# Bias row first, odd rows of the upsampling on VectorE, last Gram product ahead of the last tap

## Chip, cores and metric

One Trainium2 chip, one of its cores. The metric is the time of one execution in device microseconds, as a median over runs. The engines are TensorE (PE in the rows), VectorE (DVE), ScalarE (ACT), GpSimd (POOL) and SyncE (SP), which issues the transfers.

## What is computed

Two layers on x of 4 x 256 x 64 x 64 in float32.

```python
# layer 0
q, k, v = wq @ xf + bq, wk @ xf + bk, wv @ xf + bv        # 32, 32 and 256 channels, 4096 pixels
attn = softmax(einsum('bdi,bdj->bij', q, k), axis=-1)
x = einsum('bcj,bij->bci', v, attn) + x
# layer 1, on x1 = x[:, :128] and x2 = x[:, 128:]
q_l, k_l, v_l = (conv3x3(x1, w) * BNS for w in (wq, wk, wv))
q_h = spectral_transform(x2) * BNS                        # 2x2 mean, 1x1 convs around an rfft2
k_h, v_h = (conv3x3(x2, w, stride=2) * BNS for w in (wk2, wv2))
attn_h = upsample2x_align(channel_attn(q_h, k_h, v_h))    # 8 heads of 16 channels
attn_l = channel_attn(q_l, k_l, v_l)
out = conv1x1(concat([attn_h, attn_l]), w_out) + b_out
```

The upsampling is bilinear with aligned corners, 32 x 32 to 64 x 64. Each 3x3 convolution has a bias.

## The kernel before

The kernel runs one image after the other in a loop on every engine; the order on each engine is written out by hand and held together by semaphores. Every float32 product is made of three matmuls: high by high, high by low and low by high part (`three`, L338 to L340), where ScalarE mostly writes the high part and VectorE the low part by a subtraction (the helper `sub`, whose line is L962 in the rows).

The stages of an image, with their times in image 0, are these. From 24.7 to about 80 us the projection: eight chunks of 512 pixels, cast by GpSimd (`x_hi`, L1375) or ScalarE (L731), their low part made by VectorE, then multiplied (`project`, L378 to L383 and the value rows). Then the attention of layer 0 until about 630 us (L350, L357, L426 to L428). Then the convolutions of layer 1 in transformed tiles ("units") with the spectral steps between them. Then the tail: half-size convolutions for the key and value of x2 (`half_conv`), Gram products, the small softmax chain, folding the softmax result into the output weights (`fold_weights`, L590), the upsampling and the output matmuls. In the last image the tail runs from about 2864 to 2934 us.

At the start SP loads the weights, image chunks, constants (`cst`) and only after the last chunk the bias row `brow` (L301), 1 KB each into two partitions. VectorE's program at the start is: clear `maxcol`, split the weights (waits for ScalarE's cast), scale five bias columns (L1266, waits for the constants), clear `sel` and `bias_qk`, wait for the bias row, six small steps on it (L1273 to L1277 and a subtraction), and then the loop over images, which begins with the split of the first two chunks.

In the tail, VectorE does the softmax chain in five steps (`chain`), with ScalarE doing a square root, an exponential (each needs its own function table) and a copy. The upsampling works in four quarters q. `up_across(b, q)` makes the rows twice as wide: a difference (L1217), a copy of the edges (L1218), two products (L1220, L1221) and two sums (L1223, L1225), all on 7 to 9 rows. `up_down(b, q)` makes twice as many rows: a difference of adjacent rows (L1236), an edge copy in quarters 0 and 3, a product for the even rows (L1244) and a sum (L1246). GpSimd makes the odd rows: a product (L1563) and a sum (L1566), which wait for VectorE's difference, and VectorE's next `up_down` waits for them. When both are there, ScalarE makes the high part of the quarter (`up_high`, L941) and VectorE the low part (`up_lo_quarter`), and TensorE starts the outputs of that quarter, which ScalarE evacuates (L953) and SP stores. ScalarE's `up_high` of quarter q + 1 stands in its queue behind the first evacuation of quarter q. SP issues the next image's first two chunks once the low part of quarter 1 is done.

TensorE's order in the tail is: value taps 2 to 5 of the second half, Gram product with `H2[0]`, taps 6 to 8 (done: `cv_ps`), one low output, Gram product with `H2[1]` (done: `g_ps`, which starts the second softmax chain), outputs, `fold_weights(b, 1)`, and then per quarter the upsampled outputs. ScalarE evacuates the value bank (`evac`, L721) as soon as the taps are done; TensorE's fourth low output goes to the same bank and waits for that.

Of the kernel before, what the change touches and what calls it, by code (L numbers as in the profile page):

```python
# [21 lines left out]
ALU = mybir.AluOpType  # L22
ACT = mybir.ActivationFunctionType
# [76 lines left out]
def build(nc, x, weights, weights2, consts, brow, d_store, out):  # L100
    ctx = ExitStack()
    with ctx:
# [85 lines left out]
        w_in, c_in, w_hi, w_lo, prep = (sem(n) for n in ("w_in", "c_in", "w_hi", "w_lo", "prep"))  # L188
# [16 lines left out]
        up_d, up_rest, up_h, up_l = sem("up_d"), sem("up_rest"), sem("up_h"), sem("up_l")  # L205
# [7 lines left out]
        UP_STEPS = 10  # L213
# [51 lines left out]
        def _(sp):  # L265
            sp.dma_start(stage[:, 0:W_L], weights[:, 0:W_L]).then_inc(w_in, 16)
            for s in range(2):
                sp.sem_inc(x_in[s], 16)
            for s in range(4):
                sp.sem_inc(out_dma[s], 16)  # L270
            def load(b, c2):

                for s in range(2):
# [22 lines left out]
            load(0, 0)  # L296
            sp.dma_start(cst[:, :], consts).then_inc(c_in, 16)
            with sp.Fori(1, NCH // 2) as c2:
                load(0, c2)
            for r in (0, 32):  # L300
                sp.dma_start(stage[r:r + 1, W_L:W_L + GW], brow).then_inc(b_in, 16)  # L301
# [33 lines left out]
        def _(pe):  # L335
# [261 lines left out]
            pe.wait_ge(c_in, 16)  # L597
            pe.wait_ge(prep, 1)
            apart(pe)
            with pe.Fori(0, B) as b:  # L600
# [9 lines left out]
                for qt in range(QT):  # L610
                    first_maxima(b, NCH // 2, 0, qt)
                maxima_rows(b * NCH, b * M_PER_IMAGE + NT)
# [65 lines left out]
                half_conv(ps[:, V_BANKS[1], :], value_w, 1, range(6, 9)).then_inc(cv_ps, 1)  # L678
# [11 lines left out]
                output(0, 0, True)  # L690
                pe.wait_ge(t_l, b * 20 + 20)
                gram(H2[1], L2[1], False, True).then_inc(g_ps, 1)
                for s in (1, 2):
                    output(0, s, True)
# [19 lines left out]
        def _(act):  # L714
# [162 lines left out]
            act.wait_ge(prep, 2)  # L877
            with act.Fori(0, B) as b:
# [59 lines left out]
                def up_high(i):  # L938
                    act.wait_ge(up_d, 1 + b * (4 * UP_STEPS) + (i + 1) * UP_STEPS)
                    act.wait_ge(up_rest, b * 8 + 2 * i + 2)  # L940
# [19 lines left out]
        def _(dve):  # L960
# [243 lines left out]

            def up_across(b, q):
# [4 lines left out]
                v, dx = v_hw[:, r0:r1], d_x(n)  # L1210
                e0 = 1 + (b * 4 + q) * UP_STEPS
# [9 lines left out]
                dve.tensor_tensor(wide_o[:, r0:r1, 0:K], dx, row(odd, n), ALU.mult).then_inc(up_d, 1)  # L1221
                dve.wait_ge(up_d, e0 + 3)
# [428 lines left out]
```

## Time and profile before

| | us |
|---|---|
| median of 3 runs (lowest, highest) | 2936.04 (2934.8, 2938.92) |
| the profiled execution's own time | 2935.83 |
| its span, first to last instruction | 2934.0 |
| TensorE busy | 2846.8 (97%) |
| VectorE busy | 2098.2 (72%) |
| ScalarE busy | 1551.4 (53%) |
| GpSimd busy | 584.5 (20%) |
| mean granted clock of TensorE | 0.991 of full speed |

The rows further down come from that one execution. All times are counted from the start of the span. A matmul's row lasts longer than its distance to the next, since matmuls overlap. Idle time of TensorE, and time at the lower clock, is what the other engines and transfers cost.

### The profile page before, as it was taken

How to read it: one execution, taken by the hardware profiler on the slowest of the kernel's cores; microseconds unless marked ns; L12 is line 12 of the kernel's file. 1: busy time of each engine (PE TensorE's matmuls, PEld its weight loads, DVE VectorE, ACT ScalarE, POOL GpSimd, SP SyncE). 2: the span in 40 equal slices, each digit the busy share in tenths (PEclk: the TensorE clock that was granted, in tenths of full speed). 3: DMA queues.
4: the chain of work that ended last, by engine and by line, in shares of the span. 5: the costliest groups of instructions: out<-in, count | busy, mean ns of one | idle time of the engine just before them, and what ended most of it. 6: DMA issues, size and time to landing. Idle time of an engine off the chain costs nothing.

```text
span 2934.0 us, 58917 instructions
## 1 busy us (share of the span) xinstructions
PE 2846.8 (97%) x20372; PEld 2654.8 (90%) x20372; DVE 2098.2 (72%) x3563; ACT 1551.4 (53%) x2770; POOL 584.5 (20%) x770
## 2 busy tenths in 40 slices
PE   6999999999899999999989999999998999999998
PEld 5899999998699999999779999999977999999997
DVE  5777777686767777768777777776867777776676
ACT  4555555634555555553455555555345555555534
POOL 2245001460300000236130000023512000011351
PEclk9999999999999999999999999999999999999999
DMA  2200000100300000010020000001012000000101
GB/s 76 80 12 8 0 0 0 56 2 4 113 1 0 0 0 0 0 56 1 30 87 1 0 0 0 0 0 56 1 48 70 1 0 0 0 0 0 56 1 58
DMA packets 22783, 60.05 MB, mean 20 GB/s; under 512 B 1890, under 2 KB 4196, under 8 KB 21348
## 3 DMA queue, kind: packets, MB, share of 16 engines
q1 hardware_dynamic: 22628, 58.14, 5.7%
q8 instruction: 78, 1.28, 0.2%
q14 instruction: 77, 0.63, 0.1%
HBM read 37.36 MB, written 20.77 MB: 20 GB/s over the span
## 4 chain that ended last, share of the span: by engine, by line
PE 88%; DVE 5%; issue 4%; DMA 1%; ACT 1%; DVEq 0%; POOL 0%; SPq 0%; ACTq 0%; POOLq 0%
PE ps L426 17%; PE ps L428 17%; PE ps L427 16%; PE ps L350 8%; PE ps L357 7%; PE ps L338 7%; PE ps L340 6%; PE ps L339 6%; DVE mx L992 1%; PE ps L468 1%; PE ps L344 1%; PE ps L363 1%; DMA out<-stage 1%; DVE vlo L962 1%; DMA image<-x 1%
## 5 line engine op out<-in xcount | busy, mean ns | idle before, releaser
L426 PE MATMUL ps<-vhi,ring 128*128 128x258 f32 x4096 | 1160.8, 283 | 0.7
L962 DVE TENSOR_TENSOR ring<-ps,ring 128x512 fp32r<-128x512 f32 x1084 | 740.1, 683 | 585.4 <-ACT ps L816 567.9
L428 PE MATMUL ps<-vhi,ring 128*128 128x258 f32 x4096 | 1157.4, 283 | 0.0
L427 PE MATMUL ps<-vlo,ring 128*128 128x256 f32 x4096 | 1153.2, 282 | 0.0
L815 ACT ACTIVATE ring<-ps 128x512 fp32r<-128x512 f32 x1024 | 613.9, 599 | 842.6 <-PE ps L350 842.6
L427 PEld LDWEIGHTS ps<-vlo,ring 128*128 128x128 f32 x4096 | 776.0, 189 | 44.7
L426 PEld LDWEIGHTS ps<-vhi,ring 128*128 128x128 f32 x4096 | 777.1, 190 | 36.3 <-DVE stage L1060 6.5
L428 PEld LDWEIGHTS ps<-vhi,ring 128*128 128x128 f32 x4096 | 776.6, 190 | 0.0
L816 ACT ACTIVATE ps<-ps 128x512 f32<-128x512 f32 x1024 | 608.6, 594 | 0.0
L986 DVE TENSOR_REDUCE mx<-ps 128x1 f32<-128x512 f32 x896 | 591.6, 681 | 1.2 <-PE ps L357 1.1
L350 PE MATMUL ps<-qk 128*128 (+1 forms) x1024 | 414.0, 405 | 8.8 <-DVE ring L962 6.2
L357 PE MATMUL ps<-qk,qmax 96*128 96x512 f32 x896 | 318.7, 396 | 0.0
L1381 POOL CAST qmax<-qk 96x512 fp32r (+1 forms) x28 | 17.1, 612 | 1380.9 <-PE ps L412 1355.6
L350 PEld LDWEIGHTS ps<-qk 128*128 128x128 f32 x1024 | 195.4, 191 | 22.8 <-DVE ring L962 9.1
L338 PE MATMUL ps<-whi,qk 128*128 128x256 f32 x576 | 168.9, 293 | 0.0
L340 PE MATMUL ps<-whi,qk 128*128 128x256 f32 x576 | 161.8, 281 | 0.0
L339 PE MATMUL ps<-wlo,qk 128*128 128x256 f32 x576 | 161.7, 281 | 0.0
L357 PEld LDWEIGHTS ps<-qk,qmax 96*128 96x128 f32 x896 | 154.2, 189 | 0.0
L338 PE MATMUL ps<-vhi 128*128 128x512 f32 (+1 forms) x240 | 99.5, 415 | 16.0 <-DVE vlo L962 16.0
L338 PEld LDWEIGHTS ps<-whi,qk 128*128 128x128 f32 x576 | 108.5, 188 | 4.5
L339 PEld LDWEIGHTS ps<-wlo,qk 128*128 128x128 f32 x576 | 108.6, 189 | 0.2
L340 PEld LDWEIGHTS ps<-whi,qk 128*128 128x128 f32 x576 | 108.4, 188 | 0.0
(232 smaller groups left out, 3963.2 us busy)
## 6 DMA issues: line engine op xcount, KB each, us to landing
image<-x SPq DMA_DIRECT2D x32, 512.0 KB, 4.5
out<-stage SPq DMA_DIRECT2D x64, 256.0 KB, 2.4
vhi<-d_store SPq DMA_DIRECT2D x4, 1952.0 KB, 8.4
vlo<-d_store SPq DMA_DIRECT2D x4, 1952.0 KB, 12.7
stage<-weights SPq DMA_DIRECT2D x4, 488.0 KB, 3.8
d_store<-whi SPq DMA_DIRECT2D x1, 1952.0 KB, 6.3
d_store<-wlo SPq DMA_DIRECT2D x1, 1952.0 KB, 12.4
stage<-weights SPq DMA_DIRECT2D x6, 288.0 KB, 2.9
```

The lines of the kernel that those rows point to most:

```text
L338: pe.matmul(o, w_hi_ap, x_hi_ap, start=start, stop=False)
L339: pe.matmul(o, w_hi_ap, x_lo_ap, start=False, stop=False)
L340: return pe.matmul(o, w_lo_ap, x_hi_ap, start=False, stop=stop)
L350: pe.matmul(ps[:, 4 + t % 2, :], k_st[:, t * P:(t + 1) * P], q_st[:, bass.ds(group * CHUNK, CHUNK)], start=True, stop=True).then_inc(s_rea ...
L357: pe.matmul(ps[:, 6 + i % 2, :], qmax[0:96, qt * P:(qt + 1) * P], k_st[0:96, jc * CHUNK:(jc + 1) * CHUNK], start=True, stop=True).then_inc ...
L426: pe.matmul(ps[:, qt, 0:VC], hi, vhi_t[:, t, :], start=(t == 0), stop=False)
L427: pe.matmul(ps[:, qt, 0:C], hi, vlo_t[:, t, :], start=False, stop=False)
L428: last = pe.matmul(ps[:, qt, 0:VC], lo, vhi_t[:, t, :], start=False, stop=(t == NT - 1))
L815: act.activation(prob[:, t % 4, 0, :], ps[:, 4 + t % 2, :], ACT.Exp)
L816: act.activation(ps[:, 4 + t % 2, :], ps[:, 4 + t % 2, :], ACT.Exp).then_inc(p_full, 1)
L962: return dve.tensor_tensor(o, a, f(b_), ALU.subtract)
L986: dve.tensor_reduce(mx_t[:, i // NCH, i % NCH:i % NCH + 1], ps[:, 6 + i % 2, :], AX.X, ALU.max).then_inc(m_free, 1)
```

## The change

Three things are moved. The two loads of the bias row come right behind the weights, and the constants come between the first two image chunks; VectorE works on the bias row before it splits the weights, and ScalarE scales the five bias columns with a copy of its own. TensorE's wait for the constants moves to its first transposes. GpSimd's loop over the quarters of the upsampling is gone, and VectorE makes the odd rows with two more operations per quarter. Last, the Gram product with `H2[1]` goes between taps 7 and 8, ScalarE's evacuation of the value bank behind the second chain's square root and the load of the exponential's table, and VectorE does the chain's step 3 between the two halves of the across part of quarter 1.

```diff
@@ sync
             sp.dma_start(stage[:, 0:W_L], weights[:, 0:W_L]).then_inc(w_in, 16)
+            for r in (0, 32):
+                sp.dma_start(stage[r:r + 1, W_L:W_L + GW], brow).then_inc(b_in, 16)
...
-            load(0, 0)
+            load(0, 0, (0,))
             sp.dma_start(cst[:, :], consts).then_inc(c_in, 16)
+            load(0, 0, (1,))
             with sp.Fori(1, NCH // 2) as c2:
                 load(0, c2)
-            for r in (0, 32):
-                sp.dma_start(stage[r:r + 1, W_L:W_L + GW], brow).then_inc(b_in, 16)
@@ tensor
             pe.wait_ge(w_lo, 1)
-            pe.wait_ge(c_in, 16)
             pe.wait_ge(prep, 1)
...
                     first_maxima(b, NCH // 2, 0, qt)
+                pe.wait_ge(c_in, 16)
                 maxima_rows(b * NCH, b * M_PER_IMAGE + NT)
...
-                half_conv(ps[:, V_BANKS[1], :], value_w, 1, range(6, 9)).then_inc(cv_ps, 1)
+                half_conv(ps[:, V_BANKS[1], :], value_w, 1, range(6, 8))
+                pe.wait_ge(t_l, b * 20 + 20)
+                gram(H2[1], L2[1], False, True).then_inc(g_ps, 1)
+                half_conv(ps[:, V_BANKS[1], :], value_w, 1, range(8, 9)).then_inc(cv_ps, 1)
...
                 pe.wait_ge(vl_l, b * 4 + 4)
-                output(0, 0, True)
-                pe.wait_ge(t_l, b * 20 + 20)
-                gram(H2[1], L2[1], False, True).then_inc(g_ps, 1)
-                for s in (1, 2):
+                for s in range(3):
                     output(0, s, True)
                 pe.wait_ge(cv_out, b * 4 + 4)
                 output(0, 3, True)
@@ scalar
             act.wait_ge(c_in, 16)
-            act.wait_ge(prep, 2)
+            act.activation(bscaled[:, :], cst[:, K_BIAS + BL:K_BIAS + BL + 5], ACT.Copy, scale=BNS).then_inc(bias_s, 1)
+            act.wait_ge(bias_s, 1)
...
                     act.wait_ge(up_d, 1 + b * (4 * UP_STEPS) + (i + 1) * UP_STEPS)
-                    act.wait_ge(up_rest, b * 8 + 2 * i + 2)
...
                 up_high(0)
-                evac(v_h[:, CHUNK:2 * CHUNK], V_BANKS[1], bscaled[:, 4:5], b * 4 + 4)
                 chain(b, 1, 0)
                 act.activation(stat[:, 7:8], ident[:, 0:1], ACT.Exp)
+                evac(v_h[:, CHUNK:2 * CHUNK], V_BANKS[1], bscaled[:, 4:5], b * 4 + 4)
                 chain(b, 1, 1)
@@ vector
-                if q:
-                    dve.wait_ge(up_rest, b * 8 + 2 * q)
...
                 dve.tensor_tensor(up_e[:, k0 + 1:k1 + 1, :], dy, col(even, k0, k1), ALU.mult).then_inc(up_d, 1)
+
+            def up_down_add(b, q):
+
+                k0, k1 = UP_K[q]
+                dy, e0 = d_y(k1 - k0), up_first(b, q)
+                dve.tensor_tensor(up_o[:, k0:k1, :], dy, col(odd, k0, k1), ALU.mult).then_inc(up_d, 1)
                 dve.wait_ge(up_d, e0 + 9)
                 dve.tensor_tensor(up_e[:, k0 + 1:k1 + 1, :], up_e[:, k0 + 1:k1 + 1, :], wide[:, k0 + 1:k1 + 1, :], ALU.add).then_inc(up_d, 1)
+                dve.wait_ge(up_d, e0 + 10)
+                dve.tensor_tensor(up_o[:, k0:k1, :], up_o[:, k0:k1, :], wide[:, k0:k1, :], ALU.add).then_inc(up_d, 1)
...
             dve.memset(maxcol[:, :], 0.0).then_inc(prep, 1)
-            dve.wait_ge(w_hi, 1)
-            sub(wlo[:, 0:W_L], stage[:, 0:W_L], whi[:, 0:W_L]).then_inc(w_lo, 1)
-            dve.wait_ge(c_in, 16)
-            dve.tensor_scalar(bscaled[:, :], cst[:, K_BIAS + BL:K_BIAS + BL + 5], BNS, None, ALU.mult).then_inc(prep, 1)
...
             sub(bias_qk[32:33, :], b_raw[32:33, :], bias_qk[32:33, :]).then_inc(b_set, 1)
+            dve.wait_ge(w_hi, 1)
+            sub(wlo[:, 0:W_L], stage[:, 0:W_L], whi[:, 0:W_L]).then_inc(w_lo, 1)
...
                 up_across(b, 1)
-                for step in (3, 4):
-                    chain(b, 1, step)
+                chain(b, 1, 3)
+                up_across_add(b, 1)
+                chain(b, 1, 4)
                 for q in range(1, 4):
                     up_down(b, q)
+                    up_down_add(b, q)
                     if q < 3:
                         up_across(b, q + 1)
+                        up_across_add(b, q + 1)
                     up_lo_quarter(b, q)
@@ gpsimd
-                pool.wait_ge(vl_l, b * 4 + 4)
-                apart(pool)
-                for q in range(4):
-                    k0, k1 = UP_K[q]
-                    pool.wait_ge(up_d, 1 + b * (4 * UP_STEPS) + q * UP_STEPS + 8)
-                    apart(pool)
-                    pool.tensor_tensor(up_o[:, k0:k1, :], d_y(k1 - k0), col(odd, k0, k1), ALU.mult).then_inc(up_rest, 1)
-                    pool.wait_ge(up_rest, b * 8 + 2 * q + 1)
-                    apart(pool)
-                    pool.tensor_tensor(up_o[:, k0:k1, :], up_o[:, k0:k1, :], wide[:, k0:k1, :], ALU.add).then_inc(up_rest, 1)
```

`up_across_add` holds the two sums that were the end of `up_across`; `up_first(b, q)` is the count of `up_d` from which a quarter starts, and a quarter now has 12 steps instead of 10.

## Rows read from the trace of the kernel before

**Rows 1.** The page, part 1: engine, busy us, share, instructions

```profile
PE 2846.8 (97%) x20372; PEld 2654.8 (90%) x20372; DVE 2098.2 (72%) x3563; ACT 1551.4 (53%) x2770; POOL 584.5 (20%) x770
```

**Rows 2.** Waits of PE, whole span: line waited for, us, times, longest

```profile
PE ps L378 <- DVE ring L962: 27.6, 3, 24.7
```

**Rows 3.** Timeline of the first 31 us: start, us, engine, line, operation [idle before]

```profile
5.02 0.96 DVE L962 TENSOR_TENSOR wlo<-stage,whi 128x768 fp32r<-128x768 f32 x1 [2.89 <-ACT whi L875]
6.02 11.99 SPq L276 DMA_DIRECT2D image<-x  x6
6.02 1.04 POOL L1375 CAST ring<-image 128x1024 fp32r<-128x1024 f32 x1 [5.57 <-DMA image<-x]
...
9.46 0.17 DVE L1266 TENSOR_SCALAR bscaled<-cst 128x5 f32<-128x5 f32 x1 [3.48 <-DMA cst<-consts]
...
18.22 0.64 SPq L301 DMA_DIRECT2D stage<-brow  x2
...
21.62 0.41 DVE L1273 MEMSET sel<- 1x128 f32 x2 [11.59 <-DMA stage<-brow]
...
23.45 2.36 DVE L962 TENSOR_TENSOR ring<-image,ring 128x1024 fp32r<-128x1024 f32 x2
...
24.74 0.80 PE L378 MATMUL ps<-ring,whi 128*128 128x512 f32 x1 [24.74 <-DVE ring L962]
...
30.73 0.40 PE L378 MATMUL ps<-ring,whi 128*128 128x512 f32 x1
```

**Rows 4.** Timeline of VectorE, last image's tail

```profile
2904.09 0.41 DVE L1217 TENSOR_TENSOR image<-image 128x248 f32<-128x248 f32 x1
...
2907.87 0.68 DVE L1236 TENSOR_TENSOR image<-image 128x512 f32<-128x512 f32 x1
2908.59 0.69 DVE L1244 TENSOR_TENSOR image<-image,cst 128x512 f32<-128x512 f32 x1
2909.32 1.42 DVE L1246 TENSOR_TENSOR image<-image 128x512 f32<-128x512 f32 x1
2910.77 1.40 DVE L1217 TENSOR_TENSOR image<-image 128x248 f32<-128x248 f32 x1
```

**Rows 5.** Timeline of GpSimd, last image's tail

```profile
2908.74 1.45 POOL L1563 TENSOR_TENSOR image<-image,cst 128x512 f32<-128x512 f32 x1 [15.94 <-DVE image L1236]
2910.36 1.53 POOL L1566 TENSOR_TENSOR image<-image 128x512 f32<-128x512 f32 x1 [0.18 <-POOL image L1563]
```

**Rows 6.** Timeline of TensorE, last image's tail

```profile
2900.43 0.28 PE L338 MATMUL ps<-vhi 128*128 128x256 f32 x1
...
2901.83 0.39 PE L338 MATMUL ps<-qk,qmax 128*128 128x512 f32 x1
...
2906.38 0.70 PE L590 MATMUL ps<-cst,attn 128*128 128x256 f32 x2 [0.19 <-DVE attn L1200]
...
2914.79 0.50 PE L338 MATMUL ps<-vhi 128*128 128x512 f32 x1 [2.93 <-DVE vlo L962]
```

**Rows 7.** Windows: PE, PEld, DVE, ACT, POOL busy, clock, DMA, GB/s

```profile
2916.00:2920.00 4.00, 4.00 (x12) 3.10 (x12) 3.93 (x8) 1.82 (x3) 2.47 (x2) 0.57 0.37 134
803.00:814.00 11.00, 7.64 (x31) 6.30 (x31) 5.46 (x11) 4.27 (x8) 0.61 (x1) 0.53 0.00 0
```

**Rows 8.** Timeline of ScalarE, last image's tail

```profile
2899.93 0.69 ACT L721 ACTIVATE image<-ps,bscaled 128x512 f32<-128x512 f32 x1 [1.62 <-PE ps L340]
...
2902.90 1.28 ACT L946 ACT_TABLE_LOAD   x1
```

**Rows 9.** Timeline of TensorE, turn from image 1 to 2

```profile
1478.45 0.49 PE L378 MATMUL ps<-ring,whi 128*128 128x512 f32 x1 [1.34 <-DVE ring L962]
```

**Rows 10.** Timeline of ScalarE, turn from image 1 to 2

```profile
1471.55 1.06 ACT L941 ACTIVATE vhi<-image 128x1024 fp32r<-128x1024 f32 x1 [1.39 <-POOL image L1566]
...
1478.34 1.29 ACT L953 ACTIVATE stage<-ps,cst 128x512 f32<-128x512 f32 x2 [1.89 <-DMA out<-stage]
```

**Rows 11.** Line L276, image loads issued between 1461 and 1475 us

```profile
DMA to landing us min/median/max: 5.0/5.3/5.7
```

More of the change, by code:

```diff
@@ L185, in build @@
         SETS = ((0, 1, 2), (3, 4, 6))
-        w_in, c_in, w_hi, w_lo, prep = (sem(n) for n in ("w_in", "c_in", "w_hi", "w_lo", "prep"))
+        w_in, c_in, w_hi, w_lo, prep, bias_s = (sem(n) for n in ("w_in", "c_in", "w_hi", "w_lo", "prep", "bias_s"))
         dp_in, dp_hi, dp_lo, d_kept, u_in, u_f, u_hi, u_lo = (
@@ L204, in build @@
         sp_ps, sp_f, sp_hi, sp_lo, sp_z = (sem(n) for n in ("sp_ps", "sp_f", "sp_hi", "sp_lo", "sp_z"))
-        up_d, up_rest, up_h, up_l = sem("up_d"), sem("up_rest"), sem("up_h"), sem("up_l")
+        up_d, up_h, up_l = sem("up_d"), sem("up_h"), sem("up_l")
         a_dve, a_act = sem("a_dve"), sem("a_act")
@@ L210, in build @@
         out_dma = [sem(f"out_dma{i}") for i in range(4)]
-        UP_STEPS = 10
+        UP_STEPS = 12
         A_STEPS = 9
@@ L270, in _, with load @@
                 sp.sem_inc(out_dma[s], 16)
-            def load(b, c2):
-                for s in range(2):
+            def load(b, c2, parts=range(2)):
+                for s in parts:
                     sp.wait_ge(x_in[s], b * (16 * NCH // 2) + c2 * 16 + 16)
@@ L1203, in chain, with up_first @@
                     sub(fold[s][1], ps[:, 5, 2 * P:2 * P + C], fold[s][0]).then_inc(f_lo, 1)
+            def up_first(b, q):
+                return 1 + (b * 4 + q) * UP_STEPS
             def up_across(b, q):
@@ L1209, in up_across @@
                 n = r1 - r0
-                v, dx = v_hw[:, r0:r1], d_x(n)
-                e0 = 1 + (b * 4 + q) * UP_STEPS
+                v, dx, e0 = v_hw[:, r0:r1], d_x(n), up_first(b, q)
                 if q == 0:
@@ L1221, in up_across, with up_across_add @@
                 dve.tensor_tensor(wide_o[:, r0:r1, 0:K], dx, row(odd, n), ALU.mult).then_inc(up_d, 1)
+            def up_across_add(b, q):
+                r0, r1 = UP_ROWS[q]
+                v, e0 = v_hw[:, r0:r1], up_first(b, q)
                 dve.wait_ge(up_d, e0 + 3)
@@ L1230, in up_down @@
                 k0, k1 = UP_K[q]
-                dy = d_y(k1 - k0)
-                e0 = 1 + (b * 4 + q) * UP_STEPS
-                if q:
-                    dve.wait_ge(up_rest, b * 8 + 2 * q)
+                dy, e0 = d_y(k1 - k0), up_first(b, q)
                 dve.wait_ge(up_d, e0 + 6)
@@ L1244, in up_down @@
                 dve.tensor_tensor(up_e[:, k0 + 1:k1 + 1, :], dy, col(even, k0, k1), ALU.mult).then_inc(up_d, 1)
+            def up_down_add(b, q):
+                k0, k1 = UP_K[q]
+                dy, e0 = d_y(k1 - k0), up_first(b, q)
+                dve.tensor_tensor(up_o[:, k0:k1, :], dy, col(odd, k0, k1), ALU.mult).then_inc(up_d, 1)
                 dve.wait_ge(up_d, e0 + 9)
                 dve.tensor_tensor(up_e[:, k0 + 1:k1 + 1, :], up_e[:, k0 + 1:k1 + 1, :], wide[:, k0 + 1:k1 + 1, :], ALU.add).then_inc(up_d, 1)
+                dve.wait_ge(up_d, e0 + 10)
+                dve.tensor_tensor(up_o[:, k0:k1, :], up_o[:, k0:k1, :], wide[:, k0:k1, :], ALU.add).then_inc(up_d, 1)
             def up_lo_quarter(b, q):
@@ L1339, in _ @@
                 up_across(b, 0)
+                up_across_add(b, 0)
                 back(1)
@@ L1349, in _ @@
                 up_down(b, 0)
+                up_down_add(b, 0)
                 chain(b, 0, 4)
```

## The prediction, made before the changed kernel ran

> **What bounds the kernel now.** I read the page first. TensorE is busy for 97% of the span [rows 1], so a gain has to come from the 87 us in which it is not, or from matmuls that run at the lower clock. The list of waits tells where most of the 87 us are: 24.7 us stand before the first projection matmul [rows 2]. The timeline of the first 31 us then shows what stands in front of the first matmul. The weights are split by 6.0 us and the first image chunk is cast by 7.1 us, yet VectorE then stands for 11.6 us until the bias row lands at 21.6 us, because the row is loaded behind all eight image chunks (issued at 18.22) and VectorE waits for it in program order, ahead of the image split at 23.45 [rows 3]. That wait is the largest single item of the kernel. The timeline of VectorE in the last image shows the second place: the upsampling of a quarter. An operation of 128x248 takes 0.41 us at 2904.09 and 1.40 us at 2910.77, one of 128x512 takes 0.68 us at 2907.87 and 1.42 us at 2909.32 [rows 4]. Both long ones start while GpSimd runs its multiply or its add for the odd rows [rows 5]. TensorE stands 2.93 us for the low part of quarter 1 meanwhile [rows 6], and its granted clock falls behind that gap to 1.2 GHz for most of 2916 to 2920 (a mean of 0.57 [rows 7]); rows like it stand at 735, 1462 and 2189 us.
>
> **Part 1, the bias row first.** The row's two loads take 0.64 us to issue and land 2.8 us after the second [rows 3]; moved in front of the image they are issued at about 1.2 to 1.8 us and land near 4.6. VectorE's chain on the row lasts from 21.62 to 23.45, 1.83 us, so it ends at 6.4; the weight split behind it, 0.96 us, ends at 7.4. SP is later by 0.64 us for everything it issues after the row, so the first chunk is cast from 6.7 to 7.7 instead of 6.02 to 7.06. The weight split may meet this cast, at most 0.9 us. The image split starts at 7.8 and TensorE 1.29 us later (23.45 to 24.74), at 9.1. Shift: 24.74 - 9.1 = 15.6 us. The constants now stand ahead of the second chunk; the three transfers carry the same bytes, and the last of them landed at 9.46, so the second chunk lands at about 10.1, is cast by 11.2 and split by 12.4. TensorE asks for it one chunk (30.73 - 24.74 = 6.0 us) after its start, at 15.1, so this reordering is covered by 2.7 us. ScalarE's scaling of five bias columns, one small instruction, stands before its first projection work at 12; it waits for constants at about 9 and costs nothing. The six later chunks are issued in 12.0 us, one each 2.0 us, against 6.0 us of TensorE for each. Bounds: 14.7 (cast and split collide) to 16.2 us (row lands at 4.0).
>
> **Part 2, VectorE makes the odd rows.** GpSimd's two operations per quarter go. VectorE gets two more of 128x512. A dependent operation follows after 0.72 us (2907.87 to 2908.59). Independent ones overlap by about 0.09: the two image splits take 2.36 us, where one alone lets TensorE start after 1.29 [rows 3], so I count 0.69 - 0.09 = 0.60. Before, quarter 1 needs 2910.77 - 2907.87 = 2.90 us to the next quarter's first operation [rows 4]. After: 0.72 to the even product, 0.60 to the odd product, 0.60 to the even sum, 0.60 to the odd sum, 0.72 until that is complete: 3.24 us, 0.34 more. The next operation then takes 0.41 instead of 1.40 us, 0.99 less; what follows it up to the low part stays. Sum 0.34 - 0.99 = -0.65 us for quarter 1, and as much or nearly in each later one. Counted the other way, 1.2 us of added operations stand against stalls of 0.73 and 0.99. ScalarE's high part could start 3.2 us after the difference instead of behind GpSimd's sum (2910.36 + 1.53 = 2911.89 [rows 5], 4.0 us after it), so it isn't late next. The added operations of quarter 0 lie beside TensorE's half convolution, which needs the low parts behind them only at 2896, over 3 us later.
> The Trainium skill has a rule for this ("SBUF — State Buffer", "Who interferes with whom"): a VectorE instruction with two SBUF inputs and a GpSimd instruction that reads SBUF shut each other out for whole instructions. By that, the sum at 2909.32 waits until 2910.19 and ends at 2910.88, near the 2910.74 of the trace, so the trace agrees.
>
> **Part 3, Gram product ahead of the last tap.** The product is 12 matmuls, 2900.43 to 2901.83, and passes one tap and one output of three matmuls each. The 18 matmuls of six outputs lie between 2901.83 and the fold at 2906.38, whose own wait is 0.19 us [rows 6]: 0.24 us each, so the product is 1.45 us earlier and the attention chain behind it too, at 2900.6 for 2902.0. But the value tile's evacuation (0.69 us), formerly at 2899.93, now stands behind the chain's square root and the table load of 1.28 us [rows 8]: the chain reaches the load at 2901.4, the evacuation runs from 2902.84 to 2903.53. Behind it wait VectorE (first half of the across part of quarter 1, from 2903.56) and TensorE's fourth output, which needs that bank and would be reached at 2903.23: a new wait of 0.35 us. TensorE then reaches the fold at 2906.47, where it was at 2906.38 behind a wait of 0.19 us. The softmax's last step is ready at 2905.2, so TensorE decides. Net loss 0.1 us per image; bounds -0.2 and +0.5. The gain of 1.45 us is hidden by TensorE's outputs.
>
> **What arrives at the end.** In the last image the final outputs follow TensorE alone: 0.65 - 0.10 = 0.55 us earlier. The low-clock stretch costs 4 us x (1 - 0.57) = 1.7 us. The gap before it shrinks from 2.93 to 2.3 us; a gap of 1.3 us at an image turn (1478.45 [rows 9]) has no fall behind it, gaps of 2.9 us have one four times out of four. 2.3 lies between, so I take half, 0.8 us. Last image: 1.4 us.
> At the three turns ScalarE decides: its last evacuations of an image wait for output transfers (1478.34, 1.89 us [rows 10]), and these transfers follow the evacuations queued behind the high part of quarter 3. That high part waited for GpSimd until 1471.55 [rows 10]; with 0.55 to 0.65 us won in each of three quarters it could now start 1.9 us earlier. Against it stands GpSimd, which is now free: it casts the next image's two chunks as soon as they land, 5.0 to 5.7 us after their issue [rows 11], in the middle of VectorE's quarter 3 rather than after it. A cast is 1.04 us [rows 3], and GpSimd's work stalls that of VectorE [rows 4]. Two casts in the way: 0 to 2.1 us. I take 1.5, nearest to a full collision: 0.4 us per turn, 1.2 for three.
> By the same section of the Trainium skill both casts would block in full; that is rival A.
>
> **Sum.** 15.6 + 1.2 + 1.4 = 18.2 us off the profiled execution: span 2934.0, own time 2935.83, 0.2 us below the median of 2936.04. 2935.83 - 18.2 = 2917.6, against the median 2917.8. Forecast **2917.6**.
>
> **Rivals.** (A) The early casts take all of the turns: VectorE's quarter 3 is late by 2.1 us, and output transfers slip by 0.2 us a turn. 15.6 + 1.4 - 0.6 = 16.4: **2919.4**. For it: the casts fall into a busy stretch; against it: part of the cast falls between two operations. (B) The clock doesn't fall any more in any image, and the casts miss: 15.6 + 3 x 1.7 + 2.2 = 22.9: **2913**. For it: a shorter gap; against it: 2.3 us is nearer to 2.9 than to 1.4. (C) The start gives less: the small row transfers sit behind the 384 KB of weights and land like a full chunk, at 8 instead of 4.6, and everything behind is 3.4 us later: **2921**. Against it: the row landed 2.8 us after its issue with a full chunk just ahead. (D) The change moves the first matmul, but image 0 then waits for its chunks, and nothing is left of part 1: **2933**. Against it: 2.0 us of issue for each chunk against 6.0 of TensorE. (E) Slower: the 1.42 us at 2909.32 is what a sum over interleaved rows costs by itself, and GpSimd has no part in it. Then the two added operations take some 1.4 us each, 2.8 us a quarter, on the path in quarters 1 to 3 of four images: 12 x 2.8 - 15.6 = +18: **2954**. It decides from about 1.3 us a quarter on, where 12 quarters eat up part 1. Against it: the product at 2908.59, 0.69 us, writes the same interleaved rows, and the 128x248 row has both durations.
>
> **Chances.** Forecast case (2915.5 to 2919) 0.45, A 0.22, B 0.14, C 0.11, D 0.03, E 0.02, and 0.03 for something else. The stretches of low clock at the start of attention (in image 1 a mean of 0.53 over 803 to 814 [rows 7], and alike in images 2 and 3) may fall elsewhere once all times shift; each such stretch of 4 us is worth up to 1.7 us, which widens every case by 2 us. Range for 8 in 10: 2912 to 2922. A measurement of this kernel tells about 0.2%, 5.9 us, from no change. All of the forecast case, A, B and C lie beyond it on the fast side: faster 0.94, same 0.03 (D), slower 0.03 (E and the rest).
>
> **What would show it.** Part 1: first projection matmul between 8.6 and 10 us, and no wait for the bias row longer than 3 us. Part 2: every 128x512 upsampling operation at 0.6 to 0.7 us, no GpSimd instruction in that stretch, and TensorE's wait for quarter 1 at 2.3 us. Part 3: a wait of some 0.35 us before the fourth output and the fold at an unchanged distance. Turns: GpSimd's casts at about 1467 - 16 us, some VectorE operations around them at 1 to 1.7 us. The forecast is wrong if the first matmul comes after 11 us, if projection matmuls of image 0 wait for a transfer, or if the stretch from the fold to the end is longer than the 27.6 us of before.

## The result, and the profile after

The changed kernel takes 2921.24 us (median of five runs, 2920.33 to 2922.46) where the kernel before takes 2936.0 (2934.34 to 2938.92): a ratio of 0.9949 with a 95% interval of 0.9938 to 0.996, 14.8 us or 0.5% faster. The forecast was 2917.6, so 3.6 us of the expected gain are missing. The profiled execution of the changed kernel took 2920.33 us, the shortest of the five, with a span of 2918.5, 15.5 us less than that of before; against the forecast of 18.2 it misses 2.7.

The first part of the page after stands beside [rows 1]. TensorE is as busy as before, and only the stretch in which it is not has become shorter; GpSimd has lost 45 us of work.

```profile
span 2918.5 us, 58871 instructions
PE 2846.3 (98%) x20372; PEld 2653.5 (91%) x20372; DVE 2098.7 (72%) x3594; ACT 1548.7 (53%) x2771; POOL 539.1 (18%) x738
```

The waits of TensorE, as in [rows 2] (total, times, longest): the wait for the first low part went from 24.7 to 9.2 us, the longest wait for an upsampled quarter from 2.9 to 2.3.

```profile
PE ps L339 <- DVE vlo L963: 28.1, 31, 2.3
PE ps L379 <- DVE ring L963: 14.1, 4, 9.2
...
PE ps L339 <- ACT image L722: 0.7, 4, 0.2
```

**The start.** The timeline of the first 11 us of the changed kernel, beside [rows 3]:

```profile
1.18 0.62 SPq L268 DMA_DIRECT2D stage<-brow  x2
...
4.21 0.41 DVE L1283 MEMSET sel<- 1x128 f32 x2 [1.67 <-DMA stage<-brow]
...
6.04 0.96 DVE L963 TENSOR_TENSOR wlo<-stage,whi 128x768 fp32r<-128x768 f32 x1
6.85 1.04 POOL L1392 CAST ring<-image 128x1024 fp32r<-128x1024 f32 x1 [6.40 <-DMA image<-x]
7.87 0.21 ACT L878 ACTIVATE bscaled<-cst 128x5 f32<-128x5 f32 x1 [3.06 <-DMA cst<-consts]
7.92 1.23 DVE L963 TENSOR_TENSOR ring<-image,ring 128x1024 fp32r<-128x1024 f32 x1 [0.93 <-POOL ring L1392]
...
9.20 0.80 PE L379 MATMUL ps<-ring,whi 128*128 128x512 f32 x1 [9.20 <-DVE ring L963]
9.31 1.04 POOL L1392 CAST ring<-image 128x1024 fp32r<-128x1024 f32 x1 [1.42 <-DMA image<-x]
10.38 1.23 DVE L963 TENSOR_TENSOR ring<-image,ring 128x1024 fp32r<-128x1024 f32 x1 [1.24 <-POOL ring L1392]
```

The bias row is there at 4.2 us and VectorE waits 1.67 us for it, no longer 11.6. The first matmul starts at 9.20 us for 24.74 (forecast 9.1). The second chunk is split at 11.6, well before TensorE asks for it.

**The last image.** The timeline of VectorE, quarter 1 of the upsampling, beside [rows 4]:

```profile
2893.00 0.68 DVE L1242 TENSOR_TENSOR image<-image 128x512 f32<-128x512 f32 x1
2893.72 0.69 DVE L1250 TENSOR_TENSOR image<-image,cst 128x512 f32<-128x512 f32 x1
2894.33 0.68 DVE L1256 TENSOR_TENSOR image<-image,cst 128x512 f32<-128x512 f32 x1
2894.93 0.68 DVE L1258 TENSOR_TENSOR image<-image 128x512 f32<-128x512 f32 x1
2895.53 0.68 DVE L1260 TENSOR_TENSOR image<-image 128x512 f32<-128x512 f32 x1
2896.25 0.42 DVE L1221 TENSOR_TENSOR image<-image 128x248 f32<-128x248 f32 x1
```

Every operation has its short duration, and from the difference at 2893.00 to the next quarter's first operation at 2896.25 it is 3.25 us (forecast 3.24). TensorE, beside [rows 6], where its waits were 0.19 and 2.93 us, with the new wait ahead of the fourth output:

```profile
2888.72 0.50 PE L339 MATMUL ps<-qk,qmax 128*128 128x512 f32 x1 [0.18 <-ACT image L722]
...
2891.61 0.59 PE L591 MATMUL ps<-cst,attn 128*128 128x256 f32 x2
2893.22 0.51 PE L339 MATMUL ps<-vhi 128*128 128x512 f32 x1 [1.01 <-DVE vlo L963]
...
2899.29 0.50 PE L339 MATMUL ps<-vhi 128*128 128x512 f32 x1 [2.31 <-DVE vlo L963]
```

And the window behind that wait, beside [rows 7] (columns as there, the granted clock third from the right). It is 0.57 of full speed again: 1.2 GHz for most of the 4 us, as in all four images.

```profile
2900.00:2904.00 4.00, 4.00 (x13) 3.08 (x12) 3.96 (x10) 2.29 (x4) 0.00 (x0) 0.57 0.46 165
```

**Where the time went.** The span can be cut at events that every image has: TensorE's first projection matmul, ScalarE's first instruction on a projection (L736 before, L737 after), TensorE's first matmul of the convolution units, and its last fold (L590 before, L591 after). The table adds up the starts of these instructions in the timelines, over the images; each column sums to the span.

| us | before | after | difference | forecast |
|---|---|---|---|---|
| to the first matmul | 24.7 | 9.2 | -15.5 | -15.6 |
| from it to ScalarE's first projection instruction | 3.0 | 3.0 | 0 | 0 |
| on to the units (projection, attention), 4 images | 2185.3 | 2186.3 | +1.0 | 0 |
| units to fold, 4 images | 606.2 | 606.7 | +0.5 | +0.4 |
| fold to ScalarE's next projection, 3 turns | 87.2 | 86.4 | -0.8 | -1.5 |
| fold to the end, last image | 27.6 | 26.9 | -0.7 | -1.5 |
| span | 2934.0 | 2918.5 | -15.5 | -18.2 |

So three rows carry most of the 2.7 us that the spans miss: the turns (0.7), the last image (0.8) and a stretch that the forecast left alone (1.0). The turns first.

**A turn between two images.** The timelines of VectorE, of GpSimd and of ScalarE in the changed kernel around the turn from image 1 to image 2 (before: [rows 10]; the fold is at 1437.68):

```profile
1451.97 1.46 DVE L1250 TENSOR_TENSOR image<-image,cst 128x448 f32<-128x448 f32 x1
1453.35 1.46 DVE L1256 TENSOR_TENSOR image<-image,cst 128x448 f32<-128x448 f32 x1
1454.73 0.61 DVE L1258 TENSOR_TENSOR image<-image 128x448 f32<-128x448 f32 x1
```

```profile
1451.91 1.04 POOL L1392 CAST ring<-image 128x1024 fp32r<-128x1024 f32 x1 [89.92 <-DMA image<-x]
1453.20 1.14 POOL L1392 CAST ring<-image 128x1024 fp32r<-128x1024 f32 x1 [0.25 <-DMA image<-x]
```

```profile
1455.91 1.06 ACT L942 ACTIVATE vhi<-image 128x1024 fp32r<-128x1024 f32 x1 [1.51 <-DVE image L1260]
1456.88 1.83 ACT L954 ACTIVATE stage<-ps,cst 128x512 f32<-128x512 f32 x3
...
1462.81 1.30 ACT L954 ACTIVATE stage<-ps,cst 128x512 f32<-128x512 f32 x2 [2.12 <-DMA out<-stage]
```

GpSimd has nothing else to do now, so it casts the next image's first two chunks the moment they land, and that is in the middle of VectorE's last quarter. Each cast makes one of the two products last 1.46 us, where the sum of the same size right behind takes 0.61. ScalarE's high part waits 1.51 us for the quarter, and starts 18.23 us behind the fold (1455.91 - 1437.68), where it was 18.64 before (1471.55 - 1452.91). The last evacuations then wait 2.12 us for an output transfer (1.89 before). Most of what part 2 won in the quarters is given back here; experiment 4 shows how much.

In the other two turns other operations are hit: the odd product and the even sum in the first, both sums in the third. There, a cast that starts just behind a VectorE operation is the one that waits: two casts take 2.88 us together, the product ahead of them keeps its 0.62, and the two sums behind it take 1.46 each:

```profile
2179.29 2.88 POOL L1392 CAST ring<-image 128x1024 fp32r<-128x1024 f32 x2 [90.49 <-DMA image<-x]
```

```profile
2179.27 0.62 DVE L1256 TENSOR_TENSOR image<-image,cst 128x448 f32<-128x448 f32 x1
2179.81 1.46 DVE L1258 TENSOR_TENSOR image<-image 128x448 f32<-128x448 f32 x1
2181.19 1.46 DVE L1260 TENSOR_TENSOR image<-image 128x448 f32<-128x448 f32 x1
```

### The profile page after: what moved, and what is told of

It reads as the page before. It is cut to its first block, busy times and chain, and to the rows that moved or that the text cites. A ratio compares the mean times of both kernels' runs of the same rounds, so it can differ in the third digit from the quotient of the medians.

```text
span 2918.5 us, 58871 instructions
## 1 busy us (share of the span) xinstructions
PE 2846.3 (98%) x20372; PEld 2653.5 (91%) x20372; DVE 2098.7 (72%) x3594; ACT 1548.7 (53%) x2771; POOL 539.1 (18%) x738
## 4 chain that ended last, share of the span: by engine, by line
PE 88%; DVE 5%; issue 4%; ACT 1%; DMA 1%; DVEq 0%; SPq 0%; ACTq 0%; POOL 0%; POOLq 0%
PE ps L427 17%; PE ps L429 17%; PE ps L428 16%; PE ps L351 8%; PE ps L358 7%; PE ps L339 7%; PE ps L341 6%; PE ps L340 6%; DVE mx L993 1%; PE ps L469 1%; PE ps L345 1%; PE ps L364 1%; DVE vlo L963 1%; PE ps L413 1%; DMA out<-stage 0%
```

## The experiments

The kernel before was measured again beside each group of kernels; its medians lay between 2935.2 and 2936.1 us, so medians of different groups compare to about 1 us only (the groups are 1 to 4, 7 to 10, and 5, 6 and 11; the changed kernel was measured in none of them). The segments of every traced execution stand in a table at the end of this section.

**1. Part 1 alone.** The changed kernel with parts 2 and 3 taken back: odd rows on GpSimd, Gram product and evacuation where they were.

> The kernel before with part 1 alone (bias row, constants order, start of VectorE and ScalarE); upsampling and Gram order as before. Theory T (the start gives 15.5 us, and parts 2 and 3 together give nearly nothing, since what the tails win is lost again between the turn and the units): 2920.5 us, within 1 of the changed kernel's 2921.24. Rival R (parts 2 and 3 give the forecast 2.6 us, and it is the start that gave less over the whole of image 0 than its 15.5 us): 2923.5 us. First projection matmul at 9.2 us in both.

2921.69 us (2920.3 to 2922.34), 0.995 [0.9937, 0.9964]. The changed kernel took 2921.24. Almost all of the gain is the start; parts 2 and 3 together are worth 0.45 us in the medians, less than groups can differ, where the forecast had 2.6.

**2. Part 2 taken back.**

```diff
-                dve.tensor_tensor(up_o[:, k0:k1, :], dy, col(odd, k0, k1), ALU.mult).then_inc(up_d, 1)
...
+                    pool.tensor_tensor(up_o[:, k0:k1, :], d_y(k1 - k0), col(odd, k0, k1), ALU.mult).then_inc(up_rest, 1)
```

> The changed kernel with part 2 undone: GpSimd makes the odd rows again, parts 1 and 3 stay. T: VectorE's operations at 1.4 us come back, the wait before quarter 1 is 2.9 to 3.0 us instead of 2.3, the stretch from the last fold to the end is 27.6 instead of 26.9 us; the turns lose 0.2 to 0.5 us each: 2922 to 2923 us. Rival (VectorE's two added operations cost as much as the stalls they replace): 2921.2, no change.

2921.37 us (2920.42 to 2922.03), 0.995 [0.9936, 0.9964]: 0.1 us from the changed kernel. That is the time of the rival named above, but not its mechanism: the last image shows that the edit works where nothing else comes in, fold to end 27.5 us for 26.9; the turns (86.7 for 86.4) show that it hardly does there.

**3. Part 3 taken back.**

```diff
-                half_conv(ps[:, V_BANKS[1], :], value_w, 1, range(6, 8))
-                pe.wait_ge(t_l, b * 20 + 20)
-                gram(H2[1], L2[1], False, True).then_inc(g_ps, 1)
-                half_conv(ps[:, V_BANKS[1], :], value_w, 1, range(8, 9)).then_inc(cv_ps, 1)
+                half_conv(ps[:, V_BANKS[1], :], value_w, 1, range(6, 9)).then_inc(cv_ps, 1)
```

> The changed kernel with part 3 undone: Gram product behind the first low output, evacuation of the value bank ahead of the chain, chain steps 3 and 4 together; parts 1 and 2 stay. T: part 3 costs 0.10 to 0.15 us an image, so 2920.7 us, and the wait before the fourth low output (0.18 us) is gone. Rival (part 3 is what ate the missing 3.5 us, by a wait in each image that I don't see): 2918 us.

2920.05 us (2917.65 to 2922.35), 0.9945 [0.9932, 0.9959]. Units to fold is 606.2 us instead of 606.7: part 3 costs 0.1 us an image, as forecast, or a little more. The median is 1.2 us below the changed kernel's, but its own runs span 4.7 us, so the medians neither prove nor exclude a cost of this size.

**4. The casts held back.** GpSimd waits until VectorE is through with the last quarter before it casts the next image's chunks.

```diff
                 pool.wait_ge(f_lo, b * 2 + 1)
+                pool.wait_ge(up_d, b * (4 * UP_STEPS) + 1)
```

> The changed kernel, GpSimd's casts of the next image's first chunks held back until VectorE's last upsampling sum. T: the two products of quarter 3 fall from 1.46 to 0.63 us, ScalarE's high part of quarter 3 starts 1 to 1.6 us earlier, but ScalarE's last two evacuations still wait for output transfers, so each turn wins 0 to 0.5 us: 2920 to 2921 us. Rival A (the collision of the casts is what took the turns' gain): three times 1.5 us, 2916.5 us.

2913.81 us (2911.06 to 2916.1), 0.9924 [0.991, 0.9937]: 7.4 us faster than the changed kernel in the medians, far more than I had expected, and no run of the one reaches a run of the other. The traced executions are 4.6 us apart (spans 2918.5 and 2913.9): that of this kernel took 2915.7, 1.9 us over its median, and that of the changed one 0.9 us under its. The timelines of VectorE and of ScalarE at the same turn (fold at 1436.99), beside those of the changed kernel above:

```profile
1451.27 0.63 DVE L1250 TENSOR_TENSOR image<-image,cst 128x448 f32<-128x448 f32 x1
1451.81 0.62 DVE L1256 TENSOR_TENSOR image<-image,cst 128x448 f32<-128x448 f32 x1
```

```profile
1453.99 1.05 ACT L942 ACTIVATE vhi<-image 128x1024 fp32r<-128x1024 f32 x1
1454.95 1.83 ACT L954 ACTIVATE stage<-ps,cst 128x512 f32<-128x512 f32 x3
1458.48 2.70 ACT L954 ACTIVATE stage<-ps,cst 128x512 f32<-128x512 f32 x4 [1.70 <-PE ps L341]
1463.71 2.07 ACT L737 ACTIVATE qk<-ps,cst 64x512 fp32r<-64x512 f32 x3 [2.53 <-PE ps L384]
```

The products take 0.6 us again. The high part starts 17.00 us behind the fold (1453.99 - 1436.99) instead of 18.23, 1.2 us earlier; it could start no sooner, because the evacuation ahead of it in ScalarE's queue waits 2.85 us for an output transfer until 1453.41. The last four evacuations run in one piece, without the 2.12 us for an output transfer, and ScalarE's next projection instruction comes 26.7 us after the fold instead of 28.6.

Over the three turns the high part starts 1.67, 1.23 and 1.56 us earlier than in the changed kernel, and the turns are 1.82, 1.86 and 1.74 us shorter, 5.4 in all (86.4 to 81.0). The wait of the last evacuations is gone in the second turn alone; in the first it is 1.48 us for 2.31, in the third 0.96 for 2.14.

**5. Only the second cast held back.**

```diff
                 pool.wait_ge(x_in[s], b * (16 * NCH // 2) + 32)
+                if s:
+                    pool.wait_ge(up_d, b * (4 * UP_STEPS) + 1)
```

> The changed kernel with only the second of the two casts held back until the last upsampling sum. If each cast costs VectorE its 0.83 us and ScalarE's queue passes it on, the high part of quarter 3 starts 0.8 us earlier instead of 1.2, and the time lies between 2921.2 and 2913.8: 2916.5 us. If it is a matter of a point (the last evacuations either wait for output transfers or don't), it lies near one of the two ends. If the collision isn't the cause, 2921 us.

2917.83 us (2917.0 to 2920.6), 0.9938 [0.9925, 0.9952], turns 82.9 us: between the two. Its timelines of VectorE, and of ScalarE, at the same turn (fold at 1437.17) have one long product, and 1.35 us of the wait for an output transfer. The high part starts 0.83, 0.95 and 0.84 us earlier than in the changed kernel, near the 0.8 expected, and the turns give 3.5 us:

```profile
1451.46 1.34 DVE L1250 TENSOR_TENSOR image<-image,cst 128x448 f32<-128x448 f32 x1
1452.73 0.61 DVE L1256 TENSOR_TENSOR image<-image,cst 128x448 f32<-128x448 f32 x1
```

```profile
1461.33 1.31 ACT L954 ACTIVATE stage<-ps,cst 128x512 f32<-128x512 f32 x2 [1.35 <-DMA out<-stage]
```

**6. The loads later.** The same collision avoided by another cause: SP issues the next image's first chunks behind one more store, so they land later.

```diff
-                load(b + 1, 0)
                 store(b, 1)
+                load(b + 1, 0)
```

> The changed kernel, casts not held, SP issues the next image's first two chunks behind the stores of quarter 1 instead of ahead of them, about 4 us later. The casts then fall behind VectorE's quarter 3 by themselves, and the stores of quarter 1 don't stand behind 1 MB of loads. If the collision and the queued stores are what costs the turn: as with the casts held or better, 2912 to 2914 us. If the first chunks' arrival then decides (cast, split, first matmul of the next image): 2918 us or more.

2916.0 us (2914.25 to 2916.8), 0.993 [0.9916, 0.9944], turns 81.8 us. No wait was added here, and GpSimd casts at 1454.86 and 1456.20 us, behind VectorE's last sum of the quarter at 1451.58. The high part starts 16.56 us behind the fold in all three turns, and the turns are 4.6 us shorter than in the changed kernel. With numbers 4 and 5 this speaks for the collision as the cause, and against anything else that the wait of number 4 might do. By itself number 6 doesn't prove it, since it also lets the stores of quarter 1 go ahead of the loads, and the 2.45 us that ScalarE waits for an output transfer at 1453.71 in the changed kernel are gone too. In the median it keeps 5.2 of the 7.4 us, less than the 2912 to 2914 us expected.

**7. TensorE's gap filled.** Three low outputs of quarter 2 go ahead of the wait for the upsampled quarter 1, and three of quarter 3 ahead of that for quarter 2; their inputs have long been there.

```diff
                     elif q:
-                        for s in range(4):
-                            pe.wait_ge(r_out, b * 16 + (q - 2) * 4 + (4 + s + 1))
-                            output(q, s, True)
+                        early(q, 3)
+                    if q in (1, 2):
+                        for s in range(3):
+                            early(q + 1, s)
                     pe.wait_ge(up_l, b * 4 + q + 1)
```

> The changed kernel (casts not held); three low outputs of quarter 2 are issued ahead of the wait for the upsampled quarter 1, three of quarter 3 ahead of the wait for quarter 2, so that TensorE's gap of 2.3 us is filled with work that it does later anyway. If the fall of the clock in that stretch follows from the gap, it is gone, and the last image's stretch from fold to end is 1.5 to 2 us shorter (25.0 to 25.4 instead of 26.9 us). If the fall has nothing to do with the gap, it stays and the stretch is 26.0 us or more. The turns stay bound by ScalarE's wait for output transfers: at most 0.3 us each. Time 2919 us if the gap makes the fall, 2920.5 if not.

2919.41 us (2918.03 to 2920.65), 0.9944 [0.9931, 0.9958], 1.8 us below the changed kernel, of which up to 0.8 can be the group (2935.23 for the kernel before, 2936.0 with the changed one). The wait of 2.31 us is gone, and the window behind it has the full clock:

```profile
2900.00:2904.00 4.00, 4.00 (x19) 3.31 (x18) 3.93 (x9) 1.60 (x2) 0.00 (x0) 1.00 0.62 228
```

Against the changed kernel's window above, 19 matmuls run in the 4 us instead of 13. Fold to end falls from 26.9 to 25.4 us. No image has a clock fall at quarter 1 any more. The turns gain only 0.6 us: TensorE's gap isn't gone there but has moved to quarter 3, where it is 2.99 us in the first turn, with the clock at full speed behind it.

**8. Casts held and one fold earlier.** Number 4, with `fold_weights(b, 1)` one low output earlier, where its input is ready.

```diff
-                for s in range(3):
+                for s in range(2):
                     output(1, s, True)
                 fold_weights(b, 1)
+                output(1, 2, True)
```

> The changed kernel with the casts held as in the run of 2913.81 us, and the second fold one low output earlier (ahead of output 2 of quarter 1), since the softmax is ready 1.2 us before TensorE comes to it. Theory: TensorE's wait of 1.0 us behind the fold is covered by 0.7 us of output, and VectorE starts quarter 1 0.7 us earlier: 0.7 us less in each of four tails, 2911 us. Rival (the turns are bound by output transfers that do not start earlier): 0.7 us in the last image alone, 2913 us.

2910.96 us (2909.64 to 2912.57), 0.9916 [0.9902, 0.9929]. Units to fold falls by 2.7 us in four images (606.6 to 603.9), one output each, and fold to end doesn't grow: an output that follows the fold fills part of TensorE's wait behind it.

**9. All three.** Numbers 4, 7 and 8 together.

> The changed kernel with all three: casts held, low outputs early, fold early. If they add up: 2913.8 less 0.7 x 4 for the fold, less 1.5 to 2 us in the last image for the low outputs: 2909 to 2910 us. If the early low outputs only move TensorE's wait to the next quarter: 2911 us.

2909.71 us (2907.82 to 2912.0), 0.9911 [0.9897, 0.9925]: the lowest median, 25.5 us below that of the kernel before beside it (2935.23) and 11.5 below the changed one. It is 1.3 us below number 8, with overlapping runs, so that number 9 is the faster of the two isn't shown. The filled gap gives 1.5 us in the last image and costs 1.9 in the turns (82.9 for 81.0 us). The timeline of ScalarE at the turn (fold at 1436.70) shows how: the outputs come earlier, their evacuation waits 3.55 us for a transfer, and the high part queued behind it starts 17.72 us after the fold instead of the 16.56 of number 8, though VectorE was done at 1453.2.

```profile
1453.83 0.69 ACT L960 ACTIVATE stage<-ps,cst 128x512 f32<-128x512 f32 x1 [3.55 <-DMA out<-stage]
1454.42 1.04 ACT L948 ACTIVATE vhi<-image 128x1024 fp32r<-128x1024 f32 x1
```

**10. The evacuation in the middle.** Number 9, with ScalarE's evacuation of the value bank between the square root and the table load rather than behind the load.

```diff
-                act.activation(stat[:, 7:8], ident[:, 0:1], ACT.Exp)
                 evac(v_h[:, CHUNK:2 * CHUNK], V_BANKS[1], bscaled[:, 4:5], b * 4 + 4)
+                act.activation(stat[:, 7:8], ident[:, 0:1], ACT.Exp)
```

> As the run before, and the value bank's evacuation stands between the square root and the load of the exponential's table instead of behind the load. Theory: the new wait of 0.2 us before the fourth low output goes, VectorE's across part of quarter 1 starts 0.7 us earlier, the softmax is ready at the same time; 0.1 to 0.2 us an image: 2909 us, hardly to be told from the run before. If the evacuation is what keeps the fold late: 2907 us.

2910.23 us (2909.14 to 2912.25), 0.9913 [0.9899, 0.9926]. The fold comes 0.4 us earlier per image (602.1 for 603.9), and the rest gives it back: no difference that the runs can tell.

**11. Number 9 with the loads later.**

> Casts held, low outputs and fold early (2909.71 us), and the loads behind the stores of quarter 1. If both gains at the turn add up: 2907 us. If the next image's first chunks are late: 2911 us or more.

2912.67 us (2910.26 to 2913.42), 0.9917 [0.9904, 0.9931]. It doesn't add to the held casts; once these are held, the later loads only delay them (1456.70 and 1458.06 us).

**12. The kernel before, a second time,** unchanged, for a second trace of it.

> The kernel before, unchanged, for a second trace of it. In the first, the four stretches from ScalarE's first projection instruction to the first unit sum to 2185.3 us; in the traces of the changed kernel and its variants they sum to 2185.7 to 2188.6. If the places where the clock falls in these stretches differ from execution to execution and that is all, this sum lies anywhere in 2185 to 2188. If the earlier start of image 0 makes them longer, it is 2185.3 again, within 0.2.

2937.04 us against 2935.89 for the same kernel beside it, 1.0001 [0.999, 1.0012]. Its traced execution has a span of 2936.5 us, its first matmul at 25.8 instead of 24.7, and 2186.2 us in the projection and attention rows instead of 2185.3. One trace is thus uncertain by 1.1 us at the start and by 0.9 us in that stretch, with nothing changed.

The segments, cut as in the table above (us, from one traced execution each; the 3.0 us between the first matmul and ScalarE's first instruction is left out):

| kernel | first matmul | to units, 4 | units to fold, 4 | turns, 3 | fold to end | span |
|---|---|---|---|---|---|---|
| before | 24.7 | 2185.3 | 606.2 | 87.2 | 27.6 | 2934.0 |
| before, again | 25.8 | 2186.2 | 606.3 | 87.6 | 27.7 | 2936.5 |
| changed | 9.2 | 2186.3 | 606.7 | 86.4 | 26.9 | 2918.5 |
| 1, part 1 alone | 9.3 | 2186.6 | 606.2 | 87.2 | 27.6 | 2919.9 |
| 2, without part 2 | 9.1 | 2186.6 | 606.7 | 86.7 | 27.5 | 2919.6 |
| 3, without part 3 | 9.3 | 2188.6 | 606.2 | 86.4 | 27.0 | 2920.5 |
| 4, casts held | 9.5 | 2186.9 | 606.6 | 81.0 | 26.9 | 2913.9 |
| 5, second held | 9.2 | 2187.0 | 607.0 | 82.9 | 26.9 | 2916.0 |
| 6, loads later | 9.1 | 2185.8 | 606.7 | 81.8 | 26.9 | 2913.3 |
| 7, gap filled | 8.8 | 2188.0 | 606.8 | 85.8 | 25.4 | 2917.7 |
| 8, 4 and fold | 9.5 | 2186.5 | 603.9 | 81.0 | 26.9 | 2910.7 |
| 9, all three | 9.2 | 2185.7 | 603.9 | 82.9 | 25.4 | 2910.2 |
| 10, evacuation | 9.0 | 2187.2 | 602.1 | 83.7 | 25.4 | 2910.4 |
| 11, 9 and 6 | 9.5 | 2188.0 | 604.0 | 81.8 | 25.4 | 2911.6 |

## Why the prediction was right or wrong

**What bounds the kernel, and part 1: right.** The wait for the bias row was the item to remove. The row lands at 4.2 us (forecast 4.6), the weight split ends at 7.0 (7.4), the first matmul comes at 9.20 (9.1), and after it no projection matmul of image 0 waits for a chunk. The predicted collision of weight split and first cast cost nothing visible: they share only 0.15 us, 6.85 to 7.00, and the cast has its 1.04 us. Rivals C and D fell. Experiment 1 shows that part 1 alone gives 14.0 us of the 14.8.

That is 1.4 us less than the shift of its first matmul (24.7 to 9.3). In the segments 1.3 us of it stand in the projection and attention row (2186.6 for 2185.3), and the second trace of the kernel before has 2186.2 there. In the 13 other traces this row lies between 2185.7 and 2188.6, and in the stretch the clock falls at other places (in image 0 of the kernel before at 38 to 41 and 79 to 86 us, of the changed one at 60 to 70). But the time at 1.2 GHz, added up over this row, is 40.8 us in the kernel before, in its second trace, in the changed kernel and in experiment 1, so it isn't more of it that makes the row longer; whether its place does was not tried. That the first trace of before was a short one in this row explains 0.9 us in the spans. The medians, in which such differences should even out, still show 14.0; why is open.

**Part 2: its durations and its place right.** 3.25 us for 3.24, the next operation 0.42 for 0.41, TensorE's wait for quarter 1 2.31 us for 2.3. Rival E, that an interleaved sum costs 1.42 us by itself, fell: the sums take 0.68. The 0.55 us for the last image are there too: fold to end without part 2 is 27.5 us, with it 26.9.

**Part 3: right, and without effect.** The fourth output waits 0.18 us for 0.35, and the fold comes 0.1 us later per image, as forecast, since TensorE's outputs hid the Gram product's gain.

**The last image: the clock term failed.** I took half of 1.7 us because 2.3 us of gap lay between one that had no fall behind it (1.3) and one that had (2.9). The fall came behind the gap of 2.31 us in four images out of four, and the term was nought. Over the six kernels with a gap of 2.3 to 2.4 us at quarter 1 (the changed one and experiments 3, 4, 5, 6 and 8) it came 20 times in 24, so a half was too much. Experiment 7 takes the gap away, the fall goes with it, and the last stretch shortens by 1.5 us. That is gap and fall together; what the fall costs alone no run separates. Half a term is the mean of two cases, and neither case gives it: from the fold on the last image gains 0.7 us, which is part 2's 0.65 alone.

**The turns: right up to the high part, not beyond it.** The step said that the high part of quarter 3 could start 1.9 us earlier, less 1.5 for two casts, which is 0.4 net. With the casts held it starts 16.56, 17.00 and 16.69 us behind the fold in the three turns, in the kernel before 18.63 to 18.64: 1.9 us on average. The changed kernel has 18.23, 18.23 and 18.25: the casts cost 1.5 us there, and 1.66 on VectorE (two products of 1.46 instead of 0.63). Net 0.4 us, as forecast. But I carried this 0.4 us through to the turn unchanged, and the three turns gained 0.55, 0.18 and 0.02 us, 0.75 for 1.2.

What takes the rest is open: the last evacuations wait for output transfers, 2.12 us in the turn shown for 1.89 before, but the two traces of the kernel before differ by 0.4 us in the same row (87.2 and 87.6), as much as is missing. Where more is given, the turn follows the high part roughly one to one: 4.5 us earlier in sum brought 5.4 (experiment 4), 2.6 brought 3.5 (5), and 5.0 brought 4.6 (6). Rival A had the mechanism, the two casts in the way of quarter 3, but its price of 2.1 us was too high, and the 0.4 us net that it denied were there.

The Trainium skill ("SBUF — State Buffer", "Who interferes with whom") says that the pair of ports shared by VectorE and GpSimd is an exclusive lock, and that the order of issue decides which of the two is blocked. The trace agrees: the cast that starts at 1451.91, 0.06 us ahead of the product, keeps its 1.04 us and the product takes 1.46; the one that starts at 1453.20, inside the first product, takes 1.14; and in the third turn, where the product at 2179.27 is 0.02 us ahead, it keeps its 0.62 us and the casts take 2.88 instead of 2.08.

My expectation for experiment 4, that holding the casts back would bring little since the output transfers would still bind, fell because I took the wait for a transfer as a fixed end. The turn became shorter also where such a wait stayed (1.48 us in the first turn, 0.96 in the third).

**The rivals.** B fell: the clock falls in all four images. Its term for the turns, 1.7 us each, was wrong as well: in image 0 of experiment 3 there is no fall behind a gap of 2.31 us, and the turn behind it takes 28.85 us, where it takes 28.77 in the changed kernel, with a fall. The measured time is nearest to rival C's 2921, though C's mechanism is refuted; that the two numbers meet is chance.

**The range** of 2912 to 2922 held the time. It did so because it reached down to rival B and up to rival C; the time lies 2.2 us above the forecast case of 2915.5 to 2919, and that case had too little for a stretch that is 1.0 us longer and a last image in which the clock falls again. The chances don't add up as stated: the four fast cases make 0.92 and not 0.94, E and the rest 0.05 and not 0.03.

## What to carry to other kernels

An engine that is relieved starts its next work at once: look up which of its waiting work becomes free to start, and on which other engine's critical stretch that falls; here one added wait was worth 7.4 us in the medians (5.4 in the three turns of the trace), and the two edits that made it necessary less than 1. A wait for a transfer behind a stall is no reason to leave the stall alone: the turns became shorter although some of these waits stayed. And a tiny transfer that a program needs early belongs early in the queue: nearly all of this change's gain came from part 1, whose main step is to move two loads of 1 KB.

## What the hardware did that I had not expected

A GpSimd cast of 1.04 us lengthens a VectorE operation with two inputs in SBUF from 0.63 to 1.46 us, once per cast, whether it meets the products or the sums (both occur in the three turns of the changed kernel); with the second cast held back one product is long in the turn shown (1.34 us).

The length of a gap doesn't decide whether TensorE's clock falls behind it. In experiment 4 the gap at quarter 1 is 2.32 us in image 0 and 2.38 us in image 1; the windows behind them have the full clock in the one and 0.57 in the other, with 18 matmuls for 12:

```profile
720.00:724.00 4.00, 4.00 (x18) 3.22 (x19) 3.93 (x9) 1.67 (x3) 0.00 (x0) 1.00 0.98 323
1445.00:1449.00 4.00, 4.00 (x12) 3.17 (x11) 3.93 (x10) 1.92 (x3) 0.00 (x0) 0.57 0.96 305
```

Experiment 8 has the same lengths on both sides. Its gaps at quarter 1 are 2.39, 2.31, 2.39 and 2.31 us in the four images; the first two have no fall behind them, the last two have one. The second and the fourth, with the windows behind them:

```profile
1443.30 0.50 PE L339 MATMUL ps<-vhi 128*128 128x512 f32 x1 [2.31 <-DVE vlo L964]
2891.50 0.50 PE L339 MATMUL ps<-vhi 128*128 128x512 f32 x1 [2.31 <-DVE vlo L964]
```

```profile
1444.00:1448.00 4.00, 4.00 (x19) 3.22 (x18) 3.96 (x10) 2.27 (x4) 0.00 (x0) 1.00 0.96 330
2892.00:2896.00 4.00, 4.00 (x12) 3.08 (x12) 3.93 (x11) 2.07 (x3) 0.00 (x0) 0.57 0.49 182
```

Experiment 7 has gaps of 2.9 to 3.0 us at quarter 3 in all three turns and no fall behind any; the same length at quarter 1 had one 16 times out of 16 (the two traces of before, experiments 1 and 2). Nor is quarter 3 free of falls: in experiment 9 the gap there is 2.85 us in the first turn, without a fall, and 2.47 in the second, with one. What else decides is open. The forecast's ruler of 1.3, 2.3 and 2.9 us was thus no good ruler, and a comparison of kernels that are 1 us apart is at the edge of what one trace can show, since a fall that comes or goes moves up to 1.3 us of matmuls (6 of 18 in a window of 4 us).
